# Decoder block on one core: the setup ahead of batch 0 reordered (loads, query norms, separable part)

## The edit

- Loads are issued by first use, each group with a semaphore of its own, and each engine waits only for what it reads next. TensorE begins after gamma, the identity and `bg` instead of after all 19 constants.
- wq times gamma is done by ScalarE in two pieces (columns 0 to 255, then the rest) instead of by VectorE in one.
- The query norms (`query_norms`, `norms_t` on TensorE; `query_sums`, `query_norms` on VectorE; `query_power` on GpSimd) come before the separable part is complete; `scores1(0, 0)` waits for the null keys (`s_nkeys`) and no longer for all weights.
- The separable part: VectorE does all sums and remainders, in two halves of 1024 columns; ScalarE does the six wide copies to bfloat16; GpSimd does none of it.
- Its scratch moves from `kx` and `v2` to `x2`, which is first written at the end of batch 0, so ScalarE no longer waits for `s_split` when it enters the first body.
- `relational_bias` moves behind the first `maxima`.

```diff
--- before.py
+++ after.py
@@ -149,14 +149,16 @@
         psum_e, rec = sb("psum_e", [P, NPAIR, 4]), sb("rec", [P, NPAIR, 4])
-        lr_f = kx[:, :, :].rearrange("p c s -> p (c s)")
+        early = x2[:, :, :].rearrange("p n d -> p (n d)")
+        lr_f = early[:, 2048:4096]
         g_flat = g[:, :, :, :].rearrange("p t h s -> p (t h s)")
         lr_r = g_flat[:, 2048:4096]
         lr_p = g_flat[:, 4096:4096 + SPLIT * 1024].bitcast(BF16).rearrange("p (k n) -> p k n", k=SPLIT)
         la_p = g_flat[0:LR, 7168:7168 + SPLIT * P].bitcast(BF16).rearrange("p (k n) -> p k n", k=SPLIT)
-        lr_high, lr_low = v2[:, 0, 3 * S:4 * S], v2[:, 1, 3 * S:4 * S]
-        lr_turns = [v2[:, 0, n * S:(n + 1) * S] for n in range(3)]
-        lr_whole = [v2[:, 1, n * S:(n + 1) * S] for n in range(3)]
+        lr_box = early[:, 6 * S:8 * S].rearrange("p (k s) -> p k s", k=2)
+        lr_high, lr_low = lr_box[:, 0, :], lr_box[:, 1, :]
+        lr_turns = [early[:, n * S:(n + 1) * S] for n in range(3)]
+        lr_whole = [early[:, (3 + n) * S:(4 + n) * S] for n in range(3)]
         masks = pt[:, 0, 0, 0:NT * P].rearrange("p (t s) -> p t s", t=NT)
@@ -178,6 +180,9 @@
         s_const, s_w2 = sem("s_const"), sem("s_w2")
+        s_gamma, s_null_in, s_lr_in, s_xwk, s_xwv = (
+            sem("s_gamma"), sem("s_null_in"), sem("s_lr_in"), sem("s_xwk"), sem("s_xwv"))
+        s_terms, s_parts, s_nkeys, s_kqs = sem("s_terms"), sem("s_parts"), sem("s_nkeys"), sem("s_kqs")
         s_wkv, s_wq, s_wout = sem("s_wkv"), sem("s_wq"), sem("s_wout")
         s_zero, s_set_v, s_set_pe = sem("s_zero"), sem("s_set_v"), sem("s_set_pe")
         s_nss, s_nr, s_nk = sem("s_nss"), sem("s_nr"), sem("s_nk")
@@ -262,35 +267,32 @@
         block = ctx.enter_context(nc.Block())
-        LOADS_CONST, LOADS_W2 = 19, 5
+        LOADS_CONST, LOADS_W2 = 9, 3
         LOADS_LR = 2 * SPLIT
         @block.sync
         def _(sp):
-            sp.dma_start(x_in, a["x"][0]).then_inc(s_x, 16)
-            sp.dma_start(nrow[:, 0:DH], a["null_k"]).then_inc(s_const, 16)
-            for dst, src in ((qs, "q_scale"), (ks, "k_scale"), (gamma, "gamma"), (null_v, "null_v"), (bq, "bq"),
-                             (bk, "bk"), (bv, "bv")):
-                sp.dma_start(dst, a[src]).then_inc(s_const, 16)
-            for dst, src in ((ident[:], "ident"), (v2[:, :, 3 * S:4 * S], "box_lr"), (lr_k[:], "lr_k"),
-                             (lr_wg[:], "lr_wg"), (masks, "masks"), (head_sums[:], "head_sums"),
-                             (fconst[:], "fconst"), (key_mask[:], "key_mask"),
-                             (head_mask[:], "head_mask"), (kron_w[:], "kron_w")):
-                sp.dma_start(dst, a[src]).then_inc(s_const, 16)
-            sp.dma_start(bg_r[:], a["bg"].partition_broadcast(SPLIT)).then_inc(s_const, 16)
-            sp.dma_start(x_t, a["x_t"][0]).then_inc(s_xt, 16)
-            sp.dma_start(wkv[:], a["wkv"]).then_inc(s_wkv, 16)
-            sp.dma_start(wq, a["wq"]).then_inc(s_wq, 16)
-            sp.dma_start(box_i, a["box_i"][0].partition_broadcast(JB)).then_inc(s_box, 16)
-            sp.dma_start(box_j[:], a["box_j"][0]).then_inc(s_box, 16)
-            sp.dma_start(wout, a["wout"]).then_inc(s_wout, 16)
-            sp.dma_start(ctx_t, a["ctx_t"][0]).then_inc(s_ctx, 16)
-            sp.dma_start(xwk[:], a["xwk"]).then_inc(s_w2, 16)
-            sp.dma_start(xwv[:], a["xwv"]).then_inc(s_w2, 16)
-            sp.dma_start(xwq[:], a["xwq"]).then_inc(s_w2, 16)
-            sp.dma_start(xwo[:], a["xwo"]).then_inc(s_w2, 16)
-            sp.dma_start(bo[:], a["bo"].partition_broadcast(P)).then_inc(s_w2, 16)
+            def load(semaphore, *pairs):
+                for dst, src in pairs:
+                    sp.dma_start(dst, src).then_inc(semaphore, 16)
+
+            load(s_x, (x_in, a["x"][0]))
+            load(s_gamma, (gamma, a["gamma"]), (ident[:], a["ident"]), (bg_r[:], a["bg"].partition_broadcast(SPLIT)))
+            load(s_wkv, (wkv[:], a["wkv"]))
+            load(s_xt, (x_t, a["x_t"][0]))
+            load(s_wq, (wq, a["wq"]))
+            load(s_lr_in, (lr_box, a["box_lr"]), (lr_k[:], a["lr_k"]), (lr_wg[:], a["lr_wg"]))
+            load(s_null_in, (nrow[:, 0:DH], a["null_k"]), (qs, a["q_scale"]), (ks, a["k_scale"]), (null_v, a["null_v"]))
+            load(s_box, (box_i, a["box_i"][0].partition_broadcast(JB)), (box_j[:], a["box_j"][0]))
+            load(s_const, (masks, a["masks"]), (head_sums[:], a["head_sums"]), (fconst[:], a["fconst"]),
+                 (bk, a["bk"]), (bv, a["bv"]), (bq, a["bq"]), (head_mask[:], a["head_mask"]),
+                 (key_mask[:], a["key_mask"]), (kron_w[:], a["kron_w"]))
+            load(s_ctx, (ctx_t, a["ctx_t"][0]))
+            load(s_xwk, (xwk[:], a["xwk"]))
+            load(s_wout, (wout, a["wout"]))
+            load(s_xwv, (xwv[:], a["xwv"]))
+            load(s_w2, (xwq[:], a["xwq"]), (xwo[:], a["xwo"]), (bo[:], a["bo"].partition_broadcast(P)))
             sp.wait_ge(s_split, 3)
@@ -345,7 +347,7 @@
         @block.tensor
         def _(pe):
-            pe.wait_ge(s_const, 16 * LOADS_CONST)
+            pe.wait_ge(s_gamma, 16 * 3)
             def use(b, u):
@@ -536,9 +538,15 @@
                     project_out(bank_of(OUT1), wout, c, True)
                 pe.wait_ge(s_ctx, 16 * b + 16)
+                if b == 0:
+                    pe.wait_ge(s_xwk, 16)
                 for s in range(STEPS):
                     if 1 <= s < CH:
                         scores1(b, s)
+                    if b == 0 and s == 1:
+                        pe.wait_ge(s_seq, 1)
+                    if b == 0 and s == 4:
+                        pe.wait_ge(s_xwv, 16)
                     if s == 2 and b >= 1:
                         pe.wait_ge(s_ring_v, through(b - 1, OUT2, "v"))
                     if s < 4:
@@ -587,6 +595,8 @@
                                                  x1[:, t, k * P:(k + 1) * P], ident[:, :])
                 mm.then_inc(s_ring, 1)
                 relational(5, True)
+                if b == 0:
+                    pe.wait_ge(s_w2, 16 * LOADS_W2)
                 pe.wait_ge(s_ring_a, taken(b, X1T))
                 project(b, XQ[0], xwq, 0, xc_t)
                 relational(6, True)
@@ -664,21 +674,23 @@
             pe.wait_ge(s_wkv, 16)
             kv(-1)
             tokens_t(-1)
-            pe.wait_ge(s_nk, 1)
             for n in range(4):
+                pe.wait_ge(s_nk, min(n, 1) + 1)
                 queries(-1, n)
             keys_t(-1)
+            pe.wait_ge(s_nkeys, 1)
+            nc.tensor.transpose(psT[:, 0, 0:NULLS], nrow[:, :], ident[0:NULLS, 0:NULLS]).then_inc(s_set_pe, 1)
+            pe.wait_ge(s_const, 16 * LOADS_CONST)
+            query_norms(-1)
+            norms_t(-1)
             pe.wait_ge(s_wout, 16)
-            nc.tensor.transpose(psT[:, 0, 0:NULLS], nrow[:, :], ident[0:NULLS, 0:NULLS]).then_inc(s_set_pe, 1)
+            pe.wait_ge(s_nkeys, 2)
             for c in range(CH):
                 mm = nc.tensor.matmul(psT[0:H * NULLS, 1, 0:D], o_t[:, c, 0:H * NULLS], wout[:, c, :],
                                       start=(c == 0), stop=(c == CH - 1))
             mm.then_inc(s_set_pe, 1)
-            query_norms(-1)
-            norms_t(-1)
-            pe.wait_ge(s_w2, 16 * LOADS_W2)
-            pe.wait_ge(s_seq, 1)
+            pe.wait_ge(s_nkeys, 3)
             scores1(0, 0)
             for b in range(NB - 1):
@@ -1022,22 +1034,19 @@
                                                      ALU.mult, ALU.add, nstat[:, 0:1]))
                 nc.vector.tensor_scalar(nstat[:, 1:2], nstat[:, 0:1], NORM_FLOOR, None, ALU.max).then_inc(s_nss, 1)
                 setup(nc.vector.tensor_tensor(kqs_t, qs, ks, ALU.mult))
-                setup(nc.vector.tensor_scalar(kqs, kqs_t, HEAD_SCALE, None, ALU.mult))
+                nc.vector.tensor_scalar(kqs, kqs_t, HEAD_SCALE, None, ALU.mult).then_inc(s_kqs, 1)
                 dve.wait_ge(s_nr, 1)
                 setup(nc.vector.tensor_scalar(nrow[:, 0:DH], nrow[:, 0:DH], nstat[:, 2:3], None, ALU.mult))
-                setup(nc.vector.tensor_copy(nrow[:, DH:P], nrow[:, 0:DH]))
+                nc.vector.tensor_copy(nrow[:, DH:P], nrow[:, 0:DH]).then_inc(s_nkeys, 1)
             def weights():
                 nc.vector.tensor_tensor(o_t[:, :, 0:H * NULLS].rearrange("p c (h n) -> p c h n", n=NULLS),
                                         head_mask[:, :, :].unsqueeze(3).broadcast_to([P, CH, H, NULLS]),
-                                        null_v.unsqueeze(1).unsqueeze(1).broadcast_to([P, CH, H, NULLS]), ALU.mult)
+                                        null_v.unsqueeze(1).unsqueeze(1).broadcast_to([P, CH, H, NULLS]),
+                                        ALU.mult).then_inc(s_nkeys, 1)
                 nc.vector.tensor_tensor(kron[:, :, :], kron_w[:, :].unsqueeze(2).broadcast_to([P, H, JB // 2]),
                                         key_mask[:, :].unsqueeze(1).broadcast_to([P, H, JB // 2]), ALU.mult)
```

(151 more changed lines are left out.)

## What the kernel has to compute

```
x = layernorm(x + attn(x))      # 16 heads, dim 64, 2 null keys, causal mask, l2-normed q and k
x = layernorm(x + xattn(x, ctx, boxes))
x = layernorm(x + ffn(x))       # tree of SiLU logits, 7 levels, 8 in parallel
...
# attn
kv = x @ Wkv;  q = (layer_norm(x) * gamma) @ Wq
q = l2norm(q) * q_scale;  k = l2norm([null_k, k]) * k_scale
attn = softmax(mask(q @ k.T * 8)) ; out = (attn @ [null_v, v]) @ Wout
# xattn: a bias by pairs of boxes
delta_x = log(clip(abs((cx_i - cx_j) / w_i), 1e-3));  delta_w = log(w_i / w_j)   # y, h likewise
emb = [sin, cos](100 * [delta_x, delta_y, delta_w, delta_h] / 1000**(f/2))
g = relu(emb @ Wg.T + bg)
mn = softmax(log(clip(g, 1e-6)) + a);  out = (mn @ v) @ Wo.T + bo
```

## Baseline

| | value |
|---|---|
| median of 3 runs | 1224.42 us (1223.12 to 1225.69) |
| the profiled execution's own time | 1226.01 us |
| its span | 1224.2 us |
| mean granted TensorE clock | 0.984 |
| busy: PE, PEld | 1118.8 (91%), 780.5 (64%) |
| busy: DVE, ACT, POOL | 830.8 (68%), 636.2 (52%), 365.7 (30%) |
| chain that ended last: PE, DVE, POOL, issue, ACT | 69%, 12%, 8%, 7%, 3% |

### Profiler output for the unedited kernel

One profiled execution on the slowest core, in us unless ns is written; L12 is line 12 of the kernel. 1 busy time (PEld: TensorE's weight loads), 2 busy tenths in 40 slices (PEclk: granted clock), 3 DMA queues, 4 the chain that ended last, 5 costly groups with the idle time before them and its releaser, 6 DMA issues.

```text
span 1224.2 us, 19483 instructions
## 1 busy us (share of the span) xinstructions
PE 1118.8 (91%) x7089; PEld 780.5 (64%) x7105; DVE 830.8 (68%) x1980; ACT 636.2 (52%) x1535; POOL 365.7 (30%) x443
## 2 busy tenths in 40 slices
PE   3289999999999998999999999999998799999997
PEld 2156676767666666767676766666675566666665
DVE  4778768786887787688768886886886432434343
ACT  1464667476746755683767477646844322121211
POOL 0642345144414432361345045314522200000000
PEclk9689999999999999999999999999999999999999
DMA  7030100010001001000100010010012000000000
GB/s 262 9 92 10 39 10 1 10 40 9 1 10 48 1 5 45 10 1 10 39 10 2 10 48 1 1 38 2 1 69 75 2 0 1 18 1 18 1 18 18
DMA packets 14778, 30.05 MB, mean 25 GB/s; under 512 B 4763, under 2 KB 8603, under 8 KB 13083
## 3 DMA queue, kind: packets, MB, share of 16 engines
q1 hardware_dynamic: 14682, 28.80, 7.8%
HBM read 25.03 MB, written 3.77 MB: 24 GB/s over the span
## 4 chain that ended last, share of the span: by engine, by line
PE 69%; DVE 12%; POOL 8%; issue 7%; ACT 3%; SPq 1%; DMA 1%; another core or an unknown queue 0%; POOLq 0%; DVEq 0%; ACTq 0%
PE psO L363 9%; PE psO L514 8%; PE psT L496 8%; PE psS L712 7%; PE psO L737 7%; PE psO L530 6%; PE psS L610 5%; PE psO L523 5%; POOL q_r L1417 4%; PE psS L465 2%; PE psS L435 2%; POOL ee L1440 2%; DVE g L904 2%; POOL pn L1440 2%; ACT ee L1286 1%
## 5 line engine op out<-in xcount | busy, mean ns | idle before, releaser
L1440 POOL TENSOR_TENSOR ee<-ee,rec 128x512 f32<-128x512 f32 (+1 forms) x256 | 235.9, 932 | 156.8 <-DVE rec L975 156.8
L496 PE MATMUL psT<-ident,ee 128*128 128x128 f32 x896 | 120.6, 275 | 39.4 <-issue 26.4
L496 PEld LDWEIGHTS psT<-ident,ee 128*128 128x128 f32 x896 | 102.0, 141 | 77.3 <-issue 56.1
L1286 ACT ACTIVATE ee<-psS,sbias,q_r 128x130 f32<-128x130 f32 (+1 forms) x256 | 128.6, 525 | 20.9 <-DVE sbias L886 20.9
L1326 ACT ACTIVATE ee<-psS,nmx 128x256 f32<-128x256 f32 x256 | 100.6, 483 | 59.3 <-DVE nmx L980 58.7
L1396 ACT ACTIVATE g<-psS,inb 128x512 f32<-128x512 f32 x64 | 43.8, 687 | 168.5 <-DVE g L1136 156.9
L971 DVE CUSTOM_DVE_ANT_0 ee<-ee,g 128x256 f32<-128x256 f32 x256 | 93.7, 422 | 49.6 <-ACT ee L1326 49.6
L514 PE MATMUL psO<-pt,v 128*64 128x256 f32 (+1 forms) x1024 | 125.1, 365 | 0.0
L898 DVE COPY pt<-psT 128x512 f32<-128x512 f32 (+1 forms) x128 | 79.0, 617 | 65.9 <-PE psT L496 62.6
L712 PE MATMUL psS<-g,w_a 128*128 128x512 f32 x256 | 117.1, 601 | 0.8 <-ACT g L1386 0.8
L737 PE MATMUL psO<-w_b,g 128*128 128x256 f32 x512 | 115.6, 379 | 0.0
(11 more groups left out here) (185 smaller groups left out, 2175.4 us busy)
## 6 DMA issues: line engine op xcount, KB each, us to landing
w_b<-lr_d SPq DMA_DIRECT2D x24, 192.0 KB
inb<-in_x SPq DMA_DIRECT2D x8, 256.0 KB, 2.7
inb<-in_x_t SPq DMA_DIRECT2D x8, 256.0 KB, 2.7
inb<-in_box_i SPq DMA_DIRECT2D x8, 256.0 KB, 3.5
inb<-in_ctx_t SPq DMA_DIRECT2D x8, 256.0 KB, 2.9
w_a<-in_w_in SPq DMA_DIRECT2D x1, 2048.0 KB, 8.7
w_b<-in_w SPq DMA_DIRECT2D x1, 2048.0 KB, 8.4
out<-g SPq DMA_DIRECT2D x16, 128.0 KB, 1.8
```

Source lines behind the costliest of these rows:

```text
L496: mm = nc.tensor.transpose(psT[:, hh, lo:lo + P], src, ident[:, :])
L1286: nc.scalar.activation(ee[:, s % 3, t, hh, 0:n], psS[:, 2 * (s % 2) + hh, lo:lo + n], ACT.Exp, bias=sbias[:, s, j:j + 1], scale=q_r[:, t, ...
L1440: return nc.gpsimd.tensor_tensor(dst, ee[:, i % 3, t, :, lo:lo + n], rec[:, i, 2 * t:2 * t + 2].unsqueeze(2).broadcast_to([P, 2, n]), ALU. ...
```

## Forecast, written ahead of the run

The chain ahead of batch 0's first exponential sets the gain; later bodies, bound by TensorE, carry it through. Exponential 24 to 25 us earlier, less 2 to 4 given back: 22 us, so 1202.5 us, range 1197 to 1211.

## On the chip

Run time went down by 1.8%.

| | before | after |
|---|---|---|
| median of 4 runs | 1224.5 us | 1202.09 us (1201.66 to 1202.91) |
| ratio, 95% interval | | 0.9818 (0.9801 to 0.9835) |
| span of the profiled execution | 1224.2 us | 1200.7 us |
| mean granted TensorE clock | 0.984 | 0.993 |
| busy: PE, DVE, ACT, POOL | 1118.8, 830.8, 636.2, 365.7 | 1119.7, 821.4, 645.2, 348.1 |

The kernel is 22.4 us faster. On another chip, beside its own runs of before, it took 1200.14 us, a ratio of 0.9793 (0.9777 to 0.9809).

What follows compares the result with a forecast made beforehand.

Steps and rivals of the forecast that it cites:

- The query weights land near 9 us, the queries start near 11: Setup ahead of batch 0: wq issued seventh near 3.5, landing near 9; queries near 11 instead of 20.2, about 9 us.
- The Sin ends near 25: Separable part's Sin on ScalarE, put between the query projections: ends near 25 instead of 37.7, 12 to 13 us earlier.
- VectorE alone does ten wide operations in 12 us, and 20 us in all for 25: Separable part without GpSimd: ten tensor_tensor about 12 us, four floors 4.6, small ones 4; casts on ScalarE.
- The strongest way to the other side: 3 us is the operation's own cost: VectorE needs 18 us more, lockstep and late loads 7; about 1227.5 us.
- The norms give 5 to 6 us: GpSimd's 5.4 us power of the query norms runs beside VectorE's work, leaving the path with its waits: 5 to 6 us.
- First exponential at 47 to 48: Batch 0's first exponential, at 72.2 before, starts at about 47 to 48, 24 to 25 us earlier.
- 2 to 4 us given back because `relational_bias` stands between the first and the second maxima: Over 4 us of VectorE work that filled a wait before now stands between the maxima: 2 to 4 us lost.
- The separable operands, ready near 44, still reach SBUF in time: Separable operands, ready near 44 instead of 59, still reach SBUF well before the first relational product.

## Afterwards

### Why the prediction was right, and where its steps were off

The prediction forecast 22 us less, 1202.5 us, and 1202.09 was measured. The main cause is that the chain ahead of the first exponential of batch 0 lost 24.6 us, from 72.17 to 47.57, and that nothing behind it was slack: TensorE is busy for nine tenths of nearly every later stretch, so TensorE's transposes of the first layer norm's output (`x1`) come 23.3 us earlier and the end of the span 23.5.

What the 24.6 us consist of: the first three parts were measured by undoing each alone in the new kernel, the fourth is read from the two traces. The values are shifts of the first exponential, against another execution of the new kernel in which it came at 45.95:

- **The order of the loads: 7.5 us.** With the old order of issue alone put back, the first query matmul started 7.4 us later, the first exponential 7.5 and the transposes of `x1` 7.5, and the kernel took 0.9869 of before instead of 0.979 to 0.982. The weights of the queries, 1 MB, were the 23rd load and went out at 11.17 us; as the 7th they go out at 3.37.
- **The query norms ahead of the separable part: about 4.5 us.** Their power on GpSimd (the inverse root), 5.4 us alone, now runs beside VectorE's work. With it put back, VectorE waited 2.2 us for it and ScalarE loaded its table only behind that wait.
- **GpSimd out of the separable part: about 5 us.** With half of it given back, the first exponential came 5.1 us later and the kernel took 0.9850 of before, although VectorE then had five wide operations less. The two engines take turns: a sum or difference of 1024 columns that VectorE does in 1.21 to 1.23 us alone took 3.0 to 3.3 before, and two of them took 3.1 and 3.3 with GpSimd's half put back, and each of these ended 1.1 us behind GpSimd's operation. The Trainium skill says this in "SBUF — State Buffer", section "Who interferes with whom": the port pair that the two share is an exclusive lock, and a VectorE instruction with two inputs in SBUF contends with a GpSimd instruction that reads SBUF. These rows agree; the power of 128 x 32 values, told below, does not.
- **The Sin between the query projections: about 5 us in the profiled execution.** That is what lies between the 7.5 us at the first query and the 12.4 us at the end of the Sin in the two traces. This part was not undone by itself, so it is read and not tested. In the other execution of the new kernel the Sin ended at 22.2 and VectorE's wide operations started at 23.7, behind VectorE's own small work, so there the Sin was no longer the last gate.

The four make 22 us of 24.6. They were measured one at a time, and they need not add up: ScalarE, whose logarithms and table load end last in the new kernel, hides a part of each gain on VectorE. Read by stations of the two traces, the 24.6 us are 12.4 up to the end of the Sin, 8.6 from there to the copy to `vw` that ends VectorE's setup, and 3.6 from there to the exponential.

Step by step:

- *The query weights land near 9 us, the queries start near 11.* Missed by 1.7 us in the profiled execution. The issue time was right (3.4), but the transfer took 8.3 us where the forecast had 5.5. In the five other executions with the weights as seventh load it took 5.4 to 7.2 us and the queries started at 11.2 to 11.7, as forecast; in four of them the weights were no longer waited for. So the size of the term was sound, and the result's own execution was the late one.
- *The Sin ends near 25.* Right in the profiled execution: 25.3. The stretch from the first query to the Sin was shorter than I had allowed, 12.6 us for 14, and took up most of the late start. In the other execution the Sin ended at 22.2, 3 us ahead of the forecast.
- *VectorE alone does ten wide operations in 12 us, and 20 us in all for 25.* Right for the operations, too small as a gain: they took 1.21 to 1.23 us, and from the first of them to the copy to `vw` 18.7 us passed, but before it was 26.8 us to the same copy. The stretch gave 8.1 us where the forecast had 5.
- *The strongest way to the other side, that the 3 us of a wide VectorE operation before are its own cost and not GpSimd's company.* Refuted by the same rows, and by three GpSimd additions that nothing needed: with them the kernel took 1207.84 us, 0.9852 of before.
- *The norms give 5 to 6 us.* Too much by about 1: 4.5, since ScalarE, not VectorE, sets the exponential in the new kernel.
- *First exponential at 47 to 48.* 47.57 in the profiled execution, but 45.95 in the other one and 46.17 in the run with `relational_bias` moved. The terms of the forecast, 12 to 13, 5, and 5 to 6, add up to 22 to 24 us and not to the 24 to 25 it went on with; taken as they stand they put the exponential at 48.2 to 50.2. VectorE's larger gain made up for that slip.
- *2 to 4 us given back because `relational_bias` stands between the first and the second maxima.* Size and cause both missed. 1.4 us were given back. The second maxima cost nothing that shows, as ScalarE is busy until 51.1 and the bias is ready at 51.1. The chain runs through `relational_bias` by another way, the first reciprocal behind it, and even that is only half: with `relational_bias` moved into idle time the reciprocal was 1.2 us earlier and the time did not change (1199.99 beside 1200.14), because TensorE then set the step, with a projection of 3.7 us at a granted clock of 0.50 where before took 1.95 us at 1.00. No run opened both gates, so what makes the 1.4 us is known in part only.
- *The separable operands, ready near 44, still reach SBUF in time.* Right: their first store went out at 43.9, and the first relational product started at 84.2 without a wait.

The number came closer than its steps, and in part by luck. With its own terms the sum is 18 to 22 us, 1202.5 to 1206.5, and 22 stands at the edge of that. VectorE's stretch gave 3 us more than its term, the late weights were taken up ahead of the Sin, the return was 0.6 to 2.6 us smaller than forecast, and the measured medians differ by 22.4 us where the two profiled spans differ by 23.5, as the profiled execution of before took 1226.01 us, 1.5 above its median.

### What to carry to other kernels

A setup is a chain like any other when the body behind it has no slack. Walk it from the first load and ask at each link what it waits for; a large load that is needed first must be issued first, and here each microsecond of issue delay reached the end. Work split between VectorE and GpSimd, both streaming from SBUF, took longer here than the same work on VectorE with ScalarE's copies: compare one operation's duration with and without the other engine before counting on it. A wait that is moved away uncovers the next gate, so look for the second engine that was ready at nearly the same time.

### What the runs showed of the hardware that I had not expected

- A small VectorE instruction can be held for a chain of GpSimd ones. A scaling of 2 x 64 values (0.24 us) took 5.57 us and ended 0.05 us behind the third of three GpSimd additions in a row; it did not get in between them. The Trainium skill lists tensor_scalar among the operations that can take the shared pair ("SBUF — State Buffer", "Who interferes with whom"), and the trace agrees.
- Not every GpSimd operation locks VectorE out. While the power of 128 x 32 values ran for 6.48 us, VectorE's wide operations next to it kept their 1.21 to 1.27 us, and it was the power that grew, from 5.43. So, as far as the rough spans of GpSimd tell, the exclusive lock that the additions show does not hold for the power's whole instruction, and here the measurement decides.
- The same second query projection, eight matmuls, took 3.75 us in one execution of the new kernel and 1.97 us in another, with a granted clock of 1.00 shown for both stretches. 3.75 us is also about what eight matmuls of this size took at a granted clock of 0.50 (3.73, in the run with `relational_bias` moved). What differed isn't settled here.
- After 3.24 us without work, TensorE's granted clock fell to 0.69 and then 0.50 just as the first step of the body began. A wait in front of TensorE cost twice, once as a wait and once more in the projection behind it, 3.7 us for 1.95. In two executions of the new kernel as it is, the same wait of 3.2 us was followed by 2.55 and 3.51 us.
